# A two-layer transformer block on eight cores: three instruction streams interleaved more finely, and outer products stored in two halves

## The chip, the cores and the metric

The kernel runs on the 8 cores of one Trainium2 chip. Each core works on 16 of the 128 batches, without exchange between cores. The metric is device time in microseconds (us) of the slowest core. All arithmetic is in float32.

## The reference, cut to what matters

Two layers, each attention and then a mixture of experts, on x of shape (128, 32, 128):

```python
x = x + _L0_attn_ref(_L0_cond_ref(x, cond, ...), ...)      # softmax attention with rotary positions
x = x + _L0_ffn_ref(_L0_cond2_ref(x, cond, ...), ...)      # 8 experts, top 2, and a shared one, hidden 256
x = x + _L1_attn_ref(_L1_cond_ref(x, cond, ...), ...)      # below
x = x + _L1_ffn_ref(_L1_cond2_ref(x, cond, ...), ...)      # 8 experts, top 2, hidden 256
```

`_L1_cond_ref` projects every token to `kx`, lets its 16 heads of 8 numbers attend to one another (scores 16x16 per token, softmax, mix), and projects again. `_L1_attn_ref` then runs over the 32 steps of a batch; `h_kk` and `h_kv` are 8x8 per head:

```python
h_kk = fexp * h_kk + einsum('bhi,bhj->bhij', bkt, kt)
h_kv = fexp * h_kv + einsum('bhi,bhj->bhij', bkt, vt)
qs = cg_solve(h_kk + diag_lamb, qt, 30)
ot = einsum('bhi,bhij->bhj', qs, h_kv)
```

The kernel solves these systems directly, by an elimination.

## The kernel before, in words

A core has 512 tokens: 4 tiles of 128, or two chunks (c = 0, 1) of 256. The first part (`attention_phase`) is layer 0's attention. Everything after it is in `mixing_phase`, whose five functions `tensor`, `scalar`, `gpsimd`, `vector` and `sync` write out, for PE, ACT, POOL, DVE and SP, the order of that engine's instructions by hand: `beside` what stands among the attention's turns, `then` what follows. An engine runs its instructions in that order; semaphores (`wait_ge`) order the engines among each other. All of `then` is what the change rewrites.

There are three kinds of work in `then`:

- The mixtures, in units. Units 0 to 17 are mixture 0 (layer 0, chunk 0), 18 to 35 mixture 1 (layer 0, chunk 1), 36 to 51 mixture 2 (layer 1, chunk 0), 52 to 67 mixture 3 (layer 1, chunk 1). A unit is half of an expert: two up products on PE (L907, L908) into one of a ring of three PSUM banks, Silu on ACT (L1293), the multiplication on DVE (`unit_mul`, L1624), and, two units later on PE, the down product (L923). After every second unit ACT scales by the router's weight and POOL adds. ACT's instructions all show as L1286, the helper `copy`. `units.to(n)` emits all units below n that are still to come on that engine; `units.finish(m)` also flushes what mixture m has under way. So a unit's multiplication runs where DVE's own order has its `units.to`.
- Layer 1's attention of a chunk. First over heads: `k_x2T`, `k_xk`, `k_kx`, `k_products` (DVE L1773) and `k_scores` (PE L1032), `k_max` and `k_sub` (L1786, L1790), exponential, `k_sum`, `k_probs`, `k_weighted` (DVE, four products of 1024 elements, L1807) and `k_oT` (PE L1042, the mixing), `k_xo`, `k_y`. Then over steps: `m_project`, the norms of query and key by steps of a root (`m_norm_step`), `m_own_forgets` on POOL, `m_forgets` (PE), `m_span` (DVE, a scan, into the tile of w2, whose weights must be done with), `m_blocks` (ACT, the 128x128 forget matrices, into the tile of w13), `m_added` (DVE L1868, the outer products U0 and U1, each 128x2048), `m_states` (PE L1112: per head a 128x128 block of forgets times 128 numbers of U), `m_keep` (ACT, states out of PSUM), `m_diagonal`, `m_elimination` (DVE, 32 steps of L1901 to L1937), `m_rhs` (L1966), the back substitution (`m_back` L1972, `m_out_of_above` L1978), `m_outputs` (L1984) and `m_summed` (PE L1126), `m_gate` (L1991).
- The way from there to layer 1's mixture: the norm over a head (`s_norm` L1997 to `s_normalize` L2017), `s_ogT`, `s_x3T`, `s_t`, `s_z`, `s_base`, `s_squares` (L2023), `s_zn`, `s_znT`, the router (`s_r1`, `s_logits`, `s_weights`).

Chunk 1's attention needs mixture 1 complete (`k_x2T` waits for POOL's adds); mixture 2 and 3 need `s_znT` of chunk 0 and 1. In PE's order before, the states of chunk 0 stand behind all of mixture 1; those of chunk 1 stand alone; mixture 2 begins after `s_r1(0)`, and its first five units stand before `m_summed(1)`. DVE runs the first unit of mixture 2 during the back substitution of chunk 1.

The operand of `m_states` that streams through PE is read head by head from U_, in which the 16 heads are innermost, so with a step of 16 floats:

```python
U_ = arena([P, NC, ADDED, H1])                                                      # L753
last = nc.tensor.matmul(state[:, h, :], blocks[:, n, first + h]..., U_[:, n, :, first + h],   # L1112
```

Of the kernel before, what the change touches and what calls it, by code (L numbers as in the profile page):

```python
# [23 lines left out]
P = 128  # L24
# [553 lines left out]
NC = 2  # L578
# [44 lines left out]
HALF_HEADS = H1 // 2  # L623
PIECES = 2 * NC
# [55 lines left out]
def mixing_phase(nc, ctx, dram, ps, w, loaded, loaded_early, late, arena, x1, attention, out):  # L680
# [72 lines left out]
    U_ = arena([P, NC, ADDED, H1])  # L753
# [35 lines left out]
    m_pe = [Steps(sem(f"m_pe{c}"), names) for c, names in enumerate(("fb k q v fa0 g gate fa1 st0 st1 st2 st3 osum", "fb k q v g fa0 gate fa1 st0 st1 st2 st3 osum"))]  # L789
    m_act = steps("m_act", "fbt sqk sqq k q v gT gate db0 db1 kept0 kept1 kept2 kept3")  # L790
# [25 lines left out]
    FB_BANK, G_BANK = (ps[:, 6, 0:CH], ps[:, 3, 0:CH]), (ps[:, 3, 0:CH], ps[:, 7, 0:CH])  # L816
    FA_BANKS = (ps[:, 6, :], ps[:, 7, :]), (ps[:, 3, :], ps[:, 7, :])
    STATES = [ps[:, at:at + 2, :].rearrange("p k (h a) -> p (k h) a", h=4) for at in (0, 2)]
# [38 lines left out]
    def pieces(piece):  # L857

        n, first = piece // 2, piece % 2 * HALF_HEADS
        return n, first, STATES[piece % 2]  # L860

# [21 lines left out]
    def tensor(pe):  # L883
        def unit_up(u):
# [121 lines left out]
        def k_x2T(c):  # L1006
# [3 lines left out]
            if c:  # L1010

                pe.wait_ge(*m_act[c - 1].done("q"))
            turned(M_BANK[0], acc0[c]).then_inc(k_pe[c]("x2T"), 1)

        def k_kx(c):
            pe.wait_ge(*k_dve[c].done("xk"))
            if c:

                pe.wait_ge(*m_act[c - 1].done("v"))
            else:  # L1020
                pe.wait_ge(*su_act.done("uw1"))
# [13 lines left out]
        def k_oT(c):  # L1035
            pe.wait_ge(*k_act[c].done("sf1"))
            for n in tiles:
                pe.wait_ge(*k_dve[c].done(f"ap{n}0"))
                for o in range(H1):
                    if o == H1 // 2:  # L1040
                        pe.wait_ge(*k_dve[c].done(f"ap{n}1"))
                    last = nc.tensor.matmul(tile_(M_BANK[0], n), prod[:, (n * H1 + o) * D:(n * H1 + o + 1) * D], ident[:],  # L1042
                                            start=(o == 0), stop=(o == H1 - 1))
            last.then_inc(k_pe[c]("oT"), 1)
# [5 lines left out]
        def m_project(c):  # L1050

            pe.wait_ge(*k_act[c].done("y2T"))
            if c:

                pe.wait_ge(*m_act[c - 1].done(f"kept{PIECES - 1}"))
# [7 lines left out]
        def m_gate_rank(c):  # L1063

            if c == 0:

                pe.wait_ge(scale, END[CHUNKS - 1] // 2)
# [6 lines left out]
        def m_forgets(c, n):  # L1074
# [5 lines left out]
            elif c == 0:  # L1080

# [1354 lines left out]
```

## Time and profile before

| what | value |
|---|---|
| median of 3 runs | 344.61 us (343.62 to 367.82) |
| profiled execution | 345.06 us |
| its span on the slowest core | 342.5 us |
| spans of all cores | 339.7 to 342.5 us |
| mean granted TensorE clock | 0.905 to 0.915 of full speed |
| busy in the span: PE, DVE, ACT, POOL | 259.9, 199.6, 124.6, 56.0 us |

Times in the profile are microseconds from the start of the span, unless marked ns. Engines are PE (TensorE; PEld its weight loads), DVE (VectorE), ACT (ScalarE), POOL (GpSimd), SP. A group reads: line, engine, operation, output <- inputs, shape, count, then busy time and mean ns of one, then the engine's idle time just before and what ended it. PEclk is the granted share of TensorE's full clock. A float32 matmul of the code shows as two records.

### The profile page before, as it was taken

To read this page: it belongs to the slowest core of one execution; us is meant where nothing else is said; L and a number is where in the kernel's file an instruction comes from. 1 tells how busy PE (TensorE), PEld (TensorE's weight loads), DVE (VectorE), ACT (ScalarE), POOL (GpSimd) and SP (SyncE) were. 2 spreads that over 40 slices of the span, in tenths; PEclk is the share of its full clock that TensorE was granted. 3 is DMA by queue.
4 is the path that set the end of the run, shared out by engine and by line. 5 is a ranking of instruction groups with operands and counts; after the bars stand their busy time and mean duration, and the time that the engine had idled before them with its cause. 6 is when DMAs were issued, how large, how long until landed. Compare 5 with 4: busy or idle time off the path is not lost.

```text
span 342.5 us, 5556 instructions; the slowest of 8 cores (339.7 to 342.5 us)
## 1 busy us (share of the span) xinstructions
PE 259.9 (76%) x1711; PEld 210.0 (61%) x1711; DVE 199.6 (58%) x428; ACT 124.6 (36%) x264; POOL 56.0 (16%) x70
## 2 busy tenths in 40 slices
PE   1659879988999778879958925573990738999895
PEld 1324536666789657669828915452970626888794
DVE  0117798895854345491598079889409876533431
ACT  1001352434744842540654330033520124236653
POOL 4013331323112120120220000020000000013123
PEclk9999989999999989989996985968797558999999
DMA  7999910000000003000000000000000000000000
GB/s 181 308 325 245 312 32 2 10 1 4 2 2 0 0 5 57 0 2 0 2 2 0 2 0 0 0 1 2 0 0 0 1 0 2 1 3 0 17 0 16
DMA packets 7672, 13.15 MB, mean 38 GB/s; under 512 B 4071, under 2 KB 6413, under 8 KB 6877
## 3 DMA queue, kind: packets, MB, share of 16 engines
q1 hardware_dynamic: 7645, 12.82, 12.9%
q8 instruction: 14, 0.23, 0.3%
q14 instruction: 13, 0.11, 0.1%
HBM read 12.31 MB, written 0.51 MB: 37 GB/s over the span
## 4 chain that ended last, share of the span: by engine, by line
PE 51%; DVE 23%; issue 15%; ACT 5%; POOL 2%; DMA 1%; DVEq 1%; ACTq 0%; POOLq 0%; SPq 0%
PE ps L1112 8%; PE ps L923 7%; PE ps L907 7%; PE ps L908 6%; PE ps L230 5%; PE ps L1032 2%; PE ps L1126 2%; DVE shared L511 2%; PE ps L1042 2%; DVE shared L1929 2%; DVE shared L458 2%; DVE shared L452 2%; DVE shared L1868 1%; ACT L1286 1%; DMA shared<-start 1%
## 5 line engine op out<-in xcount | busy, mean ns | idle before, releaser
L1624 DVE TENSOR_TENSOR p_hid<-p_sil,ps 128x256 f32<-128x256 f32 x68 | 27.8, 419 | 51.5 <-ACT p_sil L1286 51.0
L1286 ACT ACTIVATE p_sil<-ps 128x256 f32<-128x256 f32 x68 | 25.2, 383 | 54.5 <-PE ps L908 50.2
L1112 PE MATMUL ps<-shared,w_w 128*128 128x128 f32 x128 | 29.0, 398 | 9.4 <-DVE shared L1868 9.4
L1112 PEld LDWEIGHTS ps<-shared,w_w 128*128 128x128 f32 x128 | 26.6, 243 | 11.5 <-issue 10.7
L923 PE MATMUL ps<-w_w,p_hid 128*128 128x128 f32 x144 | 23.9, 295 | 7.8 <-DVE p_hid L1624 7.8
L923 PEld LDWEIGHTS ps<-w_w,p_hid 128*128 128x128 f32 x144 | 22.4, 205 | 11.6 <-issue 10.0
L230 PE MATMUL ps<-shared 128*128 128x512 f32 x48 | 26.8, 692 | 1.0 <-ACT shared L358 0.8
L1042 PE MATMUL ps<-w_ident,shared 128*128 128x128 f32 x128 | 16.6, 295 | 10.3 <-DVE shared L1807 10.3
L1286 ACT ACTIVATE shared<-ps 128x256 f32<-128x256 f32 (+4 forms) x28 | 12.7, 476 | 30.9 <-PE ps L946 10.5
L1042 PEld LDWEIGHTS ps<-w_ident,shared 128*128 128x128 f32 x128 | 16.2, 210 | 10.9 <-issue 10.9
L907 PE MATMUL ps<-p_yT,w_w 128*128 128x256 f32 x72 | 22.8, 400 | 0.0
L1286 ACT ACTIVATE p_scaled<-ps,p_cw 128x128 f32<-128x128 f32 x68 | 21.2, 369 | 4.0 <-PE ps L923 2.9
L908 PE MATMUL ps<-p_yT,w_w 128*128 128x256 f32 x72 | 22.0, 387 | 0.0
L923 PEld LDWEIGHTS ps<-w_w_dn,p_hid 128*128 128x128 f32 x128 | 18.7, 191 | 4.7 <-issue 3.2
L923 PE MATMUL ps<-w_w_dn,p_hid 128*128 128x128 f32 x128 | 19.6, 277 | 2.2 <-DVE p_hid L1624 2.1
L1561 POOL TENSOR_TENSOR p_acc<-p_acc,p_scaled 128x256 f32<-128x256 f32 x16 | 12.5, 780 | 50.8 <-ACT p_scaled L1286 50.5
L907 PE MATMUL ps<-p_xnT,w_w_up 128*128 128x256 f32 x64 | 20.3, 400 | 0.0
L1561 POOL TENSOR_TENSOR p_res<-p_res,p_scaled 128x256 f32<-128x256 f32 x16 | 11.6, 724 | 49.1 <-ACT p_scaled L1286 49.0
L908 PE MATMUL ps<-p_xnT,w_w_up 128*128 128x256 f32 x64 | 19.6, 388 | 0.0
L1286 ACT ACT_TABLE_LOAD x13 | 16.7, 1283 | 6.7 <-PE ps L908 3.5
L230 PEld LDWEIGHTS ps<-shared 128*128 128x128 f32 x48 | 9.3, 212 | 11.3 <-issue 11.0
L908 PEld LDWEIGHTS ps<-p_yT,w_w 128*128 128x128 f32 x72 | 14.2, 197 | 2.1
(234 smaller groups left out, 481.5 us busy)
## 6 DMA issues: line engine op xcount, KB each, us to landing
w_w<-w SPq DMA_DIRECT2D x1, 2304.0 KB
w_w_up<-w_up SPq DMA_DIRECT2D x1, 2048.0 KB
shared<-w_qkv SPq DMA_DIRECT2D x1, 1536.0 KB, 8.9
late<-early_rows SPq DMA_DIRECT2D x1, 1183.0 KB, 13.5
w_w<-w SPq DMA_DIRECT2D x1, 1152.0 KB
w_w_dn<-w_dn SPq DMA_DIRECT2D x1, 1024.0 KB
shared<-w_out SPq DMA_DIRECT2D x1, 512.0 KB, 10.9
shared<-start SPq DMA_DIRECT2D x1, 353.0 KB, 4.0
```

The source lines that it names most:

```text
L230: last = nc.tensor.matmul(bank[:, j * 512:(j + 1) * 512], xnT[:, tile, :], w_qkv[:, part * INNER + j * 512:part * INNER + (j + 1) * 512], ...
L452: nc.vector.tensor_tensor(rc[:, i, :].rearrange("p (h f) -> p h f", f=HD), psum.rearrange("p (h f) -> p h f", f=HD), cos[:].unsqueeze(1).b ...
L458: nc.vector.tensor_tensor(rs[:, i, :].rearrange("p (h f) -> p h f", f=HD)[:, :, out], psum.rearrange("p (h f) -> p h f", f=HD)[:, :, other ...
L511: last = nc.vector.transpose(pbd[rows, :, rows], pr[rows, :, :])
L907: nc.tensor.matmul(bank[:, 0:CH], wa, x_in, start=True, stop=True)
L908: nc.tensor.matmul(bank[:, CH:2 * CH], wb, x_in, start=True, stop=True).then_inc(up, 1)
L923: last = nc.tensor.matmul(tile_(DOWN_BANKS[u // 2 % 2], n), tile_(hid[:, u % RING, :], n), weights, start=(which == 0 and n == 0), stop=(w ...
L1042: last = nc.tensor.matmul(tile_(M_BANK[0], n), prod[:, (n * H1 + o) * D:(n * H1 + o + 1) * D], ident[:], start=(o == 0), stop=(o == H1 - 1))
L1112: last = nc.tensor.matmul(state[:, h, :], blocks[:, n, first + h].rearrange("p b n -> p (b n)"), U_[:, n, :, first + h], start=True, stop= ...
L1286: return nc.scalar.activation(out_, in_, func, **kw)
L1561: tt(total, before, scaled[:, at % 2, :], ALU.add).then_inc(acc, 1)
L1624: tt(hid[:, u % RING, :], sil[:, u % RING, :], UP_BANK[u % RING][:, CH:2 * CH], ALU.mult).then_inc(mul, 1)
```

## The change

All `then` functions are written out anew. What moves against what, by unit number (`units.to`) where a unit decides:

- mixture 0/1 and the first attention of chunk 0: the exponential `f_e0(1)` on ACT after unit 15 -> after unit 20; `k_x2T(0)` on PE after unit 19 -> 18; both `k_scores(0)` after units 21 and 22 -> both after 21; the mixing after unit 30 -> 26, in four pieces; `m_project(0)` after unit 34 -> 28.
- `m_states(0, ...)` on PE behind all of mixture 1 -> first piece before unit 35. Chunk 0's states are now made in eight pieces of 4 heads, in banks 4 and 6, no longer in four of 8 heads; so ACT's `m_keep(0, ...)` are eight. `m_blocks(0, n)` waits for the ups of 26 and 34 units, `m_span(0, n)` for the downs of 22 and 26, since w13 and w2 are still in use.
- on DVE `k_xk(1)` to `k_sub(1)` from before `m_diagonal(0)` -> after it, among the elimination of chunk 0; `m_rhs(0)` and the back substitution of chunk 0 from before U0 of chunk 1 -> after it, beside `m_states(1, ...)`; `s_norm(0)` to `s_normalize(0)` from among the elimination of chunk 1 -> before its `m_diagonal(1)`.
- PE: `m_summed(0)` from behind all four pieces of `m_states(1, ...)` -> between piece 2 and 3. The router of mixture 2 and the multiplications of units 36 to 41 are in DVE's order within the elimination of chunk 1. PE emits units up to 47 before `m_summed(1)` (before: 40), and up to 50 before `s_ogT(1)` (before: 46); `s_znT(1)` comes after the flush of mixture 2.
- POOL: `m_own_forgets(0, ...)` after the adds of units up to 23 (before: after mixture 1).

The outer products, and what reads them:

```diff
-    U_ = arena([P, NC, ADDED, H1])
+    U_ = arena([P, NC, 2, ADDED, H1 // 2])
...
-            for h in range(HALF_HEADS):
-                last = nc.tensor.matmul(state[:, h, :], blocks[:, n, first + h].rearrange("p b n -> p (b n)"), U_[:, n, :, first + h],
+            for h in range(heads):
+                last = nc.tensor.matmul(state[:, h, :], blocks[:, n, first + h].rearrange("p b n -> p (b n)"),
+                                       U_[:, n, (first + h) // (H1 // 2), :, (first + h) % (H1 // 2)],
                                         start=True, stop=True)
...
-            terms = [P, D1, 2 * D1, H1]
-            tt(U_[:, n].rearrange("p (i j) h -> p i j h", i=D1), split_n(bk[c])[:, :, n, :].unsqueeze(2).broadcast_to(terms),
-               split_n(kv[c])[:, :, n, :].unsqueeze(1).broadcast_to(terms), ALU.mult).then_inc(m_dve[c](f"U{n}"), 1)
+            terms = [P, D1, 2 * D1, H1 // 2]
+            for half_ in range(2):
+                heads = slice(half_ * H1 // 2, (half_ + 1) * H1 // 2)
+                last = tt(U_[:, n, half_].rearrange("p (i j) h -> p i j h", i=D1), split_n(bk[c])[:, :, n, heads].unsqueeze(2).broadcast_to(terms),
+                          split_n(kv[c])[:, :, n, heads].unsqueeze(1).broadcast_to(terms), ALU.mult)
+            last.then_inc(m_dve[c](f"U{n}"), 1)
```

PE's new order, and DVE's from `m_key(0)` on, cut:

```diff
+            units.to(18)
+            units.flush(0)
             generated_weights()
+            units.to(19)
             k_x2T(0)
             k_kx(0)
+            units.to(22)
             k_scores(0, 0)
             k_scores(0, 1)
+            units.to(27)
+            k_mix(0, 0, 0)
...
+            units.to(28)
             k_y(0)
+            units.to(29)
             m_project(0)
+            units.to(31)
+            m_gate_rank(0)
             m_forgets(0, 0)
+            m_gate(0)
+            units.to(35)
+            m_forgets(0, 1)
+            m_states(0, 0)
+            units.to(36)
+            m_states(0, 1)
+            m_states(0, 2)
+            units.flush(1)
+            m_states(0, 3)
...
+            m_states(0, 7)
+            k_x2T(1)
+            k_kx(1)
...
```

```diff
+            m_key(0)
+            m_beta_key(0)
+            m_span(0, 0)
+            units.to(33)
+            m_added(0, 0)
+            m_span(0, 1)
+            units.to(36)
+            m_added(0, 1)
+            m_query(0)
+            m_diagonal(0)
+            k_xk(1)
+            k_kx0(1)
+            k_kx(1)
+            next(first, None)
...
+            m_key(1)
+            m_beta_key(1)
+            m_span(1, 0)
+            m_added(1, 0)
+            m_rhs(0)
+            m_span(1, 1)
+            next(back_first, None)
...
+            m_diagonal(1)
+            next(second, None)
...
+            units.to(37)
+            next(second, None)
+            units.to(38)
+            next(second, None)
+            s_weights(0, "kept")
+            units.to(39)
...
```

`next(first)` emits one step of chunk 0's elimination, `next(second)` of chunk 1's, `next(back_first)` one instruction of the back substitution.

## Rows read from the trace of the kernel before

**Rows 1.** Page, chain that ended last, shares by engine
```profile
PE 51%; DVE 23%; issue 15%; ACT 5%; POOL 2%; DMA 1%; DVEq 1%; ACTq 0%; POOLq 0%; SPq 0%
```
**Rows 2.** Busy time of each engine in ten stretches, columns in the first row
```profile
core 7: us, PE busy (x) PEld busy (x) DVE busy (x) ACT busy (x) POOL busy (x), PEclk, DMA share, GB/s
107.00:126.20 19.20, 15.91 (x99) 13.21 (x97) 8.91 (x26) 11.81 (x27) 4.36 (x6) 0.91 0.00 1
126.20:161.10 34.90, 29.23 (x193) 26.41 (x192) 17.55 (x27) 13.14 (x34) 4.50 (x5) 0.95 0.10 15
161.10:200.35 39.25, 32.31 (x178) 28.18 (x177) 21.67 (x35) 18.30 (x41) 4.94 (x6) 0.91 0.00 1
200.35:237.57 37.22, 17.84 (x92) 14.22 (x92) 33.92 (x76) 7.53 (x15) 2.23 (x2) 0.76 0.00 0
237.57:257.37 19.80, 19.03 (x84) 16.85 (x84) 6.45 (x8) 6.54 (x8) 0.00 (x0) 0.85 0.00 1
257.37:278.92 21.55, 6.85 (x36) 5.52 (x36) 18.83 (x50) 2.80 (x8) 0.70 (x1) 0.57 0.00 0
278.92:289.12 10.20, 8.58 (x36) 6.99 (x37) 6.59 (x28) 3.55 (x8) 0.00 (x0) 0.73 0.01 2
289.12:302.20 13.08, 12.19 (x70) 10.77 (x69) 9.16 (x21) 4.46 (x15) 2.17 (x3) 1.00 0.01 3
302.20:315.50 13.30, 13.09 (x94) 11.11 (x94) 3.45 (x11) 6.87 (x22) 3.32 (x5) 1.00 0.00 0
315.50:342.50 27.00, 21.61 (x130) 19.29 (x128) 8.02 (x23) 13.70 (x37) 6.79 (x10) 1.00 0.04 11
```
**Rows 3.** Chain of waits in order of time: start us, us, what
```profile
153.94 7.15 PE ps L1042 x64
...
188.18 1.96 PE ps L1032 x16
190.15 3.48 PE ps L1112 x16
...
237.82 14.41 PE ps L1112 x64
...
331.41 0.45 PE ps L923 x4
...
332.72 0.45 PE ps L923 x4
```
**Rows 4.** Timeline of DVE: start us, us, instruction, idle before it and releaser
```profile
196.60 1.18 DVE L1786 TENSOR_REDUCE shared<-shared 128x32 f32<-128x512 f32 x1 [9.78 <-ACT shared L1286]
...
257.03 0.42 DVE L1991 SCALAR_TENSOR_TENSOR shared<-shared,ps 128x256 f32<-128x256 f32 x1 [13.25 <-PE ps L1126]
```
**Rows 5.** Timeline of all engines, a table load and the matmuls behind it
```profile
118.45 1.28 ACT L1286 ACT_TABLE_LOAD   x1
...
120.97 2.04 PE L923 MATMUL ps<-w_w,p_hid 128*128 128x128 f32 x8 [2.58 <-DVE p_hid L1624]
```
**Rows 6.** Groups of instructions of DVE, by line, shapes kept apart in the first four
```profile
L1868 DVE TENSOR_TENSOR shared<-shared 128x2048 f32<-128x2048 f32 x4 | 9.1, 2280 | 0.1
L1807 DVE TENSOR_TENSOR shared<-shared 128x1024 f32<-128x1024 f32 x8 | 10.1, 1258 | 0.0
L1997 DVE TENSOR_REDUCE shared<-shared 128x32 f32<-128x256 f32 x2 | 1.2, 578 | 0.3 <-ACT shared L1286 0.3
L2023 DVE TENSOR_REDUCE p_ms<-shared 128x2 f32<-128x256 f32 x2 | 0.8, 390 | 0.5 <-ACT shared L1286 0.5
...
L1624 DVE TENSOR_TENSOR p_hid<-p_sil,ps 128x256 f32<-128x256 f32 x68 | 27.8, 418 | 51.5 <-ACT p_sil L1286 51.1 <-PE ps L923 0.4
L1773 DVE TENSOR_TENSOR shared<-shared 128x1152 f32<-128x1152 f32 x4 | 5.3, 1344 | 0.0
L1786 DVE TENSOR_REDUCE shared<-shared 128x32 f32<-128x512 f32 x2 | 2.2, 1108 | 10.7 <-ACT shared L1286 10.7
L1972 DVE TENSOR_TENSOR shared<-late 128x224 f32<-128x224 f32 (+6 forms) x7 | 2.2, 318 | 0.0
```

More of the change, by code:

```diff
@@ L1033, in k_scores, with k_mix @@
             last.then_inc(k_pe[c](f"sc{n}"), 1)
[L1035 to L1044, printed above, removed]
+        def k_mix(c, n, which):
+            if (n, which) == (0, 0):
+                pe.wait_ge(*k_act[c].done("sf1"))
+            pe.wait_ge(*k_dve[c].done(f"ap{n}{which}"))
+            for o in range(which * H1 // 2, (which + 1) * H1 // 2):
+                last = nc.tensor.matmul(tile_(M_BANK[0], n), prod[:, (n * H1 + o) * D:(n * H1 + o + 1) * D], ident[:],
+                                        start=(o == 0), stop=(o == H1 - 1))
+            if (n, which) == (NC - 1, 1):
+                last.then_inc(k_pe[c]("oT"), 1)
         def k_y(c):
@@ L1089, in m_states @@
         def m_states(c, piece):
-            n, first, state = pieces(piece)
-            if piece % 2 == 0:
+            n, first, heads, state = pieces(c, piece)
+            if first == 0:
                 pe.wait_ge(*m_act[c].done(f"db{n}"))
@@ L1248, in then @@
             m_forgets(1, 1)
-            for piece in range(PIECES):
-                m_states(1, piece)
-            s_early(0)
+            m_states(1, 0)
+            m_states(1, 1)
+            m_states(1, 2)
             m_summed(0)
+            m_states(1, 3)
             s_ogT(0)
@@ L1407, in m_keep @@
         def m_keep(c, piece):
-            n, first, state = pieces(piece)
+            n, first, heads, state = pieces(c, piece)
             act.wait_ge(*m_pe[c].done(f"st{piece}"))
@@ L1512, in then @@
             m_blocks(1, 1)
-            for piece in range(PIECES):
-                m_keep(1, piece)
+            m_keep(1, 0)
+            m_keep(1, 1)
             s_square(0)
+            m_keep(1, 2)
+            m_keep(1, 3)
             s_ogT(0)
@@ L2216, in then @@
-            next(second)
-            s_norm_guess(0)
-            next(second)
-            for step in ROOT_STEPS:
-                s_norm_step(0, step)
-                next(second)
-            s_normalize(0)
-            for _ in range(18):
-                next(second)
+            s_norm(0)
+            s_norm_mean(0)
+            s_norm_guess(0)
+            s_norm_step(0, "w0")
+            s_norm_step(0, "a0")
+            s_norm_step(0, "c0")
+            s_norm_step(0, "u0")
+            s_norm_step(0, "w1")
@@ L2248, in then @@
-            m_out_of_above(1, 3)
-            s_weights(0, "over")
-            m_back(1, 2)
-            s_weights(0, "weights")
-            m_out_of_above(1, 2)
-            units.to(G0 + 3)
-            m_back(1, 1)
-            m_out_of_above(1, 1)
+            next(second, None)
+            next(second, None)
+            next(second, None)
+            next(second, None)
+            next(second, None)
+            next(second, None)
+            next(second, None)
+            next(second, None)
@@ new lines, in then @@
+            next(second, None)
+            s_weights(0, "sum")
+            next(second, None)
+            s_weights(0, "over")
+            next(second, None)
+            units.to(40)
+            next(second, None)
+            s_weights(0, "weights")
+            next(second, None)
+            next(second, None)
+            next(second, None)
+            units.to(41)
+            next(second, None)
+            next(second, None)
+            units.to(42)
+            m_rhs(1)
+            next(back_second, None)
```

441 lines of the change are left out of this document (233 added, 208 removed).

## The prediction

> **What bounds the kernel now.** I read the chain of waits by engine first [rows 1]: TensorE (PE) holds 51% of the chain that ended last, VectorE (DVE) 23%, and 15% is "issue", mostly the gap between one DVE instruction and the next that depends on it. So no one engine bounds it; the bound changes by stage. Therefore I cut the span into ten stretches [rows 2], at the events that the diff moves: 126.2 is the start of chunk 0's first attention (x2T), 161.1 the end of its mixing products, 200.35 its `m_diagonal`, 237.57 the end of chunk 1's first outer product U0, 257.37 its `m_diagonal`, 278.92 its `m_rhs`, 289.12 its `m_outputs`, 302.2 its `s_normalize`, 315.5 the first unit of the last mixture. What to see: PE leads in 126 to 200 (29.2 of 34.9 us busy, 32.3 of 39.3), DVE alone in 200 to 238 (33.9 of 37.2), PE alone in 238 to 257 (19.0 of 19.8, DVE 6.5), DVE alone in 257 to 279 (18.8 of 21.6, PE 6.9), and PE to the end. The two engines take turns. That is what interleaving can mend: DVE stands 9.8 and 13.3 us while PE makes the states of chunks 0 and 1 [rows 4].
>
> The states themselves are long [rows 3]: 64 matmul records of chunk 1 take 14.41 us, 225 ns each, 16 in another place 218 ns; the 64 of the mixing, also 128 columns, take 7.15 us, 112 ns each. The code names the difference: the state's moving operand is read with a step of 16 floats (64 bytes). A unit of a mixture has a pitch of 1.31 us, the distance of its down products [rows 3].
>
> **The change, stretch by stretch.** The profiled execution took 345.06 us with a span of 342.5, so 2.5 us lie around the span; the median of the runs is 344.61, the same within 0.5. I keep units at 1.31 us, states at 220 ns a record (14.1 us a chunk), and sum the new order of each engine's queue.
>
> 107 to 126.2 (19.2 us). `f_e0(1)` stood ahead of unit 16 on ACT: its exponential and the Silu after it cost two table loads of 1.28 us, and PE stood 2.58 us [rows 5]. It moves behind unit 20. x2T comes after unit 18, no longer after 19: 1.31. New: 19.2 − 2.6 − 1.3 = 15.3.
>
> 126.2 to 161.1 (34.9). PE emitted units 20 to 30 here, eleven, and now 19 to 26, eight: −3.9. Unit 22 ran between the two score products and the score copies waited for unit 23; both waits go: −2.6. The first mix waited for units beyond its product; it now follows it closely: −2.4. The table loads that left the stretch before lie beside the score matmuls; `f_weights(1)` lies beside the score copies. If that cover were gone: 2.6. New 26.0.
>
> 161.1 to 200.35 (39.3). PE's 32.3 us were five units (6.6), 14.1 for the states, 3.9 for the scores of chunk 1 (two of 1.96, one shown in [rows 3]) and a rest of 7.7. The scores move behind, and of the rest x2T and kx of chunk 1, so that some 6 for y, project, forgets and gates stay. With nine units (11.8) that makes 31.9. PE waits some 4 us: for the norm chain, for U0, and for units 34 and 35, whose Silu now stands behind `m_blocks` and `m_keep(0, 0)` on ACT. New 35.9. Copies of 4 heads (eight for four) lie under the next piece. `m_diagonal(0)` is at 184.1 instead of 200.35. The added waits of `m_blocks` for `up` 26/34 and of `m_span` for `down` 22/26 are met long before: nothing; bound −0/+1.3, one unit.
>
> To U0 of chunk 1 (37.2). DVE-bound, 33.9 busy. It gains what used to be done in the idle time: products 2 × 1.34, maximum 1.1, subtraction 0.9, and xk, kx0, kx at some 0.4 each, as other products of 256 elements: +5.9. The right-hand side (under 1) and the back substitution's seven products (2.2) and seven subtractions (about as much) leave: −5.0 [rows 6]. DVE now waits for the round trip xk, PE, kx0 (+1.3), and with fewer partners some two dozen dependent instructions show their gap. With partners the old stretches show 3.3 us of gaps over 76 instructions and 2.7 over 50, some 0.05 each; I take 0.1 without, +2.6, with bounds 0 and 5. New 42.0.
>
> To `m_diagonal(1)` (19.8). DVE: the 5.0 of back substitution with span, second U, query, outputs (2.4), about 13 us; `m_summed(0)` ends at 15.9; gate and the norm chain follow, 5. PE's pieces 0 to 2 run beneath; piece 3 comes after `m_summed(0)` and ends, copied, at 20.5. New 21.0: the idle 13.3 us are filled, but with work that belonged to the stretches beside.
>
> To `m_rhs(1)` (21.6). The norm steps have left (−2), but `s_squares(0)` now waits some 1.5, the router's ten small instructions (+2) and six unit multiplies (0.34 in the stream, 0.42 alone, +2) come in: 25.0. To `m_outputs(1)` (10.2): the router's part and the wait for Silu's table are gone: 7.2. To `s_normalize(1)` (13.1): `m_summed(1)` as before, but one multiply instead of some seven in the norm chain: 11.1. PE has made units 36 to 47 meanwhile (15.7 us of work in some 20). To the last mixture (13.3, PE 13.1 busy): PE made five units in here and now mostly makes one; the chain ogT to xnT, 9.0, bounds it. The end, 27.0, keeps its 16 units and its stall for tables; the router product moves in: 27.5.
>
> Sum from 107: 15.3 + 26.0 + 35.9 + 42.0 + 21.0 + 25.0 + 7.2 + 11.1 + 9.0 + 27.5 = 220.0, against 235.5: −15.5, so 345.06 − 15.5 = **329.5 us**. SP's and POOL's queues are moved past little: the generated weights start 4 us earlier and are read 16 us after. POOL's forget products now come before the last adds of mixture 1, and x2T of chunk 1, which waits for these, stands behind eight state pieces: off the path.
>
> **The two halves.** The heads' step falls from 64 to 32 bytes in what PE reads. On DVE each outer product of 2.28 us becomes two of 1024 elements: 1.26 × 2 = 2.5, +0.2 each, bound +0.8 if they paid twice that start-up; included in the 42.0. No row shows PE at a step of 32 bytes. Its ends are 218 ns (no gain) and 112 ns (as contiguous); nothing suggests a loss. DVE shows the same kind of penalty at 64 bytes: a reduction of 256 elements takes 578 ns, contiguous 390 [rows 6]. I take 218, the nearest row. The Trainium skill (Advanced Engine Details and Errata, SBUF Cachelines) says that the fast read wants two hits in a 16-byte line. By that rule 32 bytes is as bad as 64 and this half of the change brings nothing, 329.5; were the line 64 bytes, the next case would hold. The 64-byte rows agree with both.
>
> **Rivals.**
> A, the step of 32 bytes restores 112 ns. For it: the penalty is exactly a factor of two, as if one fetch served one element where it could serve two. In chunk 0 the five pieces behind U1 shrink from 1.8 to 0.9 us, −4.5; in chunk 1 they lie under DVE: nothing. 325.0. If all were on the path it would be 13.6, the far end, which the order excludes.
>
> B, in-order coupling eats half. Each unit multiply put into a DVE chain waits for ACT's Silu; over the 68 of before this idle time is 51.5 us, 0.76 each [rows 6]. I charged none in the elimination and back substitution. With 0.76 on each of the twelve multiplies of units 36 to 47: +9.1, 338.6. Against it: three units can be ready before the first multiply.
>
> C, slower: PE's clock. In 257 to 279 the granted clock is 0.57, mostly the 1.2 GHz level, after a wait of PE; it was 0.76 in 200 to 238. If units 36 to 51, now paced by DVE, all ran at 1.2 GHz, 16 × 1.31 = 21 us would be added; with 4 us of slack that is +17, and `m_summed(1)` at that level +3.7: 350.2, slower than before. It decides from about 12 of the 16 units at the lower level (15.7, less the slack, plus 3.7, is the forecast's whole gain). Against: in 289 to 302, with units as dense as before, the clock is 1.00.
>
> **How the numbers follow.** The forecast as summed 0.50 (its own range 325 to 335), A 0.28, B 0.14, C 0.08. A measurement of this kernel can tell about 2%, here 337.7 and 351.5. The forecast and A are faster, 0.78, and 0.04 of B's spread: 0.82. The rest of B and 0.02 of C are within 2%: 0.12; slower 0.06. The range: down 8 from A's 325.0, for stretches in which I charged waits of 4 and 2.6 us that may vanish, 317; up to just beyond B, 340. It leaves out C and tails, 0.16.
>
> **What would show it.** PE's state records at 218 ns (A: 112). `m_diagonal(0)` near 184 and `m_diagonal(1)` near 247; DVE's waits of 9.8 and 13.3 us gone; the stretch to U0 of chunk 1 longer than 37.2. PE's first unit of the last mixture near 299, and the end 27 us after. Wrong if DVE waits for Silu in the second elimination (B), if the granted clock is about one half where units 36 to 51 run (C), or if chunk 0's diagonal comes after 190.

## The result, and the profile after

The changed kernel takes 0.966 of the time before (95% interval 0.957 to 0.975): faster. Ratios and times here and below leave out the executions in which cores of one die had a lower granted clock than the others and the time was longer: three of the first four of this kernel (337.32 to 337.96 us; with them its median is 337.63), two of before's and some of the experiments'. The others took 331.51, 331.88 and 333.81 us. The profiled one took 331.51, with spans of 327.1 to 329.7 us, against 329.5 predicted for an execution whose counterpart of before took 345.06. By the ratio, 345.06 would become 333.3.

The chain that ended last, shares by engine, in the changed kernel's page; it answers to [rows 1]:

```profile
PE 54%; DVE 23%; issue 11%; ACT 7%; POOL 2%; DMA 1%; DVEq 1%; POOLq 0%; ACTq 0%; SPq 0%
```

"Issue" has fallen from 15 to 11%, PE and ACT have risen. Less of the chain is gaps between dependent instructions, and more of it is PE, as the prediction's picture of engines taking turns would have it.

The same ten stretches as [rows 2], cut at the same events (x2T of chunk 0, end of mixing, both diagonals, end of U0 of chunk 1, and so on), in the changed kernel:

```profile
core 0: us, PE busy (x) PEld busy (x) DVE busy (x) ACT busy (x) POOL busy (x), PEclk, DMA share, GB/s
107.00:121.50 14.50, 13.88 (x95) 11.37 (x93) 6.23 (x18) 10.09 (x26) 4.36 (x6) 1.00 0.00 1
121.50:148.22 26.72, 22.96 (x164) 20.80 (x164) 18.54 (x32) 13.34 (x28) 2.49 (x3) 1.00 0.12 20
148.22:183.78 35.56, 33.97 (x174) 27.97 (x172) 17.58 (x34) 18.49 (x46) 7.05 (x8) 1.00 0.00 1
183.78:228.46 44.68, 24.78 (x134) 20.53 (x134) 36.29 (x69) 9.05 (x21) 2.05 (x2) 0.74 0.00 1
228.46:249.29 20.83, 18.71 (x80) 16.70 (x80) 13.47 (x35) 7.51 (x10) 0.00 (x0) 0.90 0.00 0
249.29:273.32 24.03, 19.32 (x89) 15.76 (x90) 19.80 (x56) 7.27 (x19) 1.43 (x2) 0.64 0.00 1
273.32:281.20 7.88, 7.12 (x43) 5.96 (x41) 6.70 (x20) 3.84 (x12) 2.35 (x3) 1.00 0.01 2
281.20:292.30 11.10, 9.04 (x44) 7.08 (x44) 7.33 (x17) 2.50 (x8) 1.45 (x2) 1.00 0.01 1
292.30:302.72 10.42, 8.27 (x55) 6.76 (x55) 1.76 (x5) 3.43 (x11) 0.70 (x1) 0.84 0.00 0
302.72:329.70 26.98, 22.11 (x132) 19.79 (x132) 8.45 (x26) 13.92 (x39) 7.23 (x10) 0.97 0.04 11
```

| stretch | before | predicted | measured |
|---|---|---|---|
| to x2T | 19.2 | 15.3 | 14.5 |
| to the end of mixing | 34.9 | 26.0 | 26.7 |
| to `m_diagonal(0)` | 39.3 | 35.9 | 35.6 |
| to the end of U0 of chunk 1 | 37.2 | 42.0 | 44.7 |
| to `m_diagonal(1)` | 19.8 | 21.0 | 20.8 |
| to `m_rhs(1)` | 21.6 | 25.0 | 24.0 |
| to `m_outputs(1)` | 10.2 | 7.2 | 7.9 |
| to `s_normalize(1)` | 13.1 | 11.1 | 11.1 |
| to the last mixture | 13.3 | 9.0 | 10.4 |
| to the end | 27.0 | 27.5 | 27.0 |
| sum | 235.5 | 220.0 | 222.7 |

The fourth line is where the sum missed most, by 2.7 us, and the ninth next, by 1.4; the others miss by 1.0 at most and add up to 1.4 us less than forecast. The time around the span fell from 2.5 to 1.8 us, which was no term of the sum; so the span is 2.7 us over its forecast and the execution 2.0. The chain of waits shows the long PE runs, with start, duration and records; these answer to [rows 3]:

```profile
141.00 7.38 PE ps L1047 x64
...
173.60 9.34 PE ps L1109 x40
...
229.36 11.53 PE ps L1109 x48
```

L1109 is now the states. 9.34 / 40 is 233 ns a record and 11.53 / 48 is 240, against 218 to 225 before; the higher number of each pair contains a longer first record, and from there on the records start 233 ns apart in this trace and 218 in that of before. At a step of 32 bytes the states are not faster, and not even equal. L1047, the contiguous mixing, is 115 ns. Rival A, which had the step of 32 bytes read at full rate, is out.

DVE's timeline, with the waits (in brackets) that matter; it answers to [rows 4]:

```profile
183.78 0.43 DVE L1929 TENSOR_TENSOR late<-late,p_lam 128x256 f32<-128x256 f32 x1 [7.96 <-ACT late L1300]
186.31 0.42 DVE L1791 TENSOR_TENSOR shared<-ps,p_demod_tok 128x256 f32<-128x256 f32 x1 [1.56 <-PE ps L947]
...
197.28 1.01 DVE L1814 TENSOR_REDUCE shared<-shared 128x32 f32<-128x512 f32 x1 [1.31 <-ACT shared L1300]
...
244.52 0.42 DVE L2033 SCALAR_TENSOR_TENSOR shared<-shared,ps 128x256 f32<-128x256 f32 x1 [4.46 <-PE ps L1124]
...
256.76 0.42 DVE L2065 TENSOR_REDUCE p_ms<-shared 128x2 f32<-128x256 f32 x1 [2.23 <-ACT shared L1300]
...
298.79 0.42 DVE L2065 TENSOR_REDUCE p_ms<-shared 128x2 f32<-128x256 f32 x1 [6.49 <-ACT shared L1300]
```

The waits of 9.78 and 13.25 us are gone, but two smaller ones stand in their places: 7.96 at chunk 0's diagonal, while PE makes its last state pieces, and 4.46 at chunk 0's gate. Behind the first stand the 1.56 and 1.31 us of chunk 1's attention, which has just started from nothing. The groups of the unit multiply and of the outer products, of DVE, answer to [rows 6]:

```profile
L1652 DVE TENSOR_TENSOR p_hid<-p_sil,ps 128x256 f32<-128x256 f32 x68 | 27.5, 416 | 30.9 <-ACT p_sil L1300 28.6 <-PE ps L929 2.2
L1898 DVE TENSOR_TENSOR shared<-shared 128x1024 f32<-128x1024 f32 x8 | 9.9, 1282 | 0.0
```

Idle time before the 68 multiplies fell from 51.5 to 30.9 us. The outer products take 9.9 us instead of 9.1, the +0.2 a pair of the forecast.

### The profile page after: what moved, and what is told of

The parts are those of the page before. It is cut to its first block, busy times and chain, and to the rows that moved or that the text cites. A ratio compares the mean times of both kernels' runs of the same rounds, so it can differ in the third digit from the quotient of the medians.

```text
span 329.7 us, 5579 instructions; the slowest of 8 cores (327.1 to 329.7 us)
## 1 busy us (share of the span) xinstructions
PE 263.1 (80%) x1711; PEld 210.5 (64%) x1711; DVE 201.1 (61%) x432; ACT 125.5 (38%) x268; POOL 56.2 (17%) x70
## 4 chain that ended last, share of the span: by engine, by line
PE 54%; DVE 23%; issue 11%; ACT 7%; POOL 2%; DMA 1%; DVEq 1%; POOLq 0%; ACTq 0%; SPq 0%
PE ps L1109 8%; PE ps L929 6%; PE ps L913 5%; PE ps L914 5%; PE ps L1047 5%; PE ps L230 5%; PE ps L1038 3%; PE ps L1124 2%; ACT shared L1300 2%; DVE shared L458 2%; DVE shared L452 2%; PE ps L947 2%; DVE shared L511 1%; ACT L1300 1%; DVE p_hid L1652 1%
## 5 line engine op out<-in xcount | busy, mean ns | idle before, releaser
L1652 DVE TENSOR_TENSOR p_hid<-p_sil,ps 128x256 f32<-128x256 f32 x68 | 27.5, 416 | 30.9 <-ACT p_sil L1300 28.6
L1109 PE MATMUL ps<-shared,w_w 128*128 128x128 f32 x128 | 30.9, 414 | 5.4 <-ACT w_w L1300 5.4
L1109 PEld LDWEIGHTS ps<-shared,w_w 128*128 128x128 f32 x128 | 26.4, 218 | 9.8 <-issue 7.2
L230 PE MATMUL ps<-shared 128*128 128x512 f32 x48 | 26.1, 677 | 1.0 <-ACT shared L358 0.8
L929 PEld LDWEIGHTS ps<-w_w,p_hid 128*128 128x128 f32 x144 | 20.8, 191 | 7.3 <-issue 6.0
L929 PE MATMUL ps<-w_w,p_hid 128*128 128x128 f32 x144 | 22.2, 279 | 3.3 <-DVE p_hid L1652 3.1
L1047 PE MATMUL ps<-w_ident,shared 128*128 128x128 f32 x128 | 16.5, 295 | 9.5 <-DVE shared L1835 9.5
L1047 PEld LDWEIGHTS ps<-w_ident,shared 128*128 128x128 f32 x128 | 16.2, 211 | 9.8 <-issue 9.8
L913 PE MATMUL ps<-p_yT,w_w 128*128 128x256 f32 x72 | 22.1, 388 | 0.0
L913 PE MATMUL ps<-p_xnT,w_w_up 128*128 128x256 f32 x64 | 20.9, 410 | 0.8 <-ACT p_xnT L1300 0.8
L914 PE MATMUL ps<-p_yT,w_w 128*128 128x256 f32 x72 | 21.4, 379 | 0.0
L914 PE MATMUL ps<-p_xnT,w_w_up 128*128 128x256 f32 x64 | 20.3, 401 | 0.0
L1585 POOL TENSOR_TENSOR p_res<-p_res,p_scaled 128x256 f32<-128x256 f32 x16 | 11.8, 735 | 48.8 <-ACT p_scaled L1300 48.6
```

The costliest lines, as they stand in the source:

```text
L230: last = nc.tensor.matmul(bank[:, j * 512:(j + 1) * 512], xnT[:, tile, :], w_qkv[:, part * INNER + j * 512:part * INNER + (j + 1) * 512], ...
L913: nc.tensor.matmul(bank[:, 0:CH], wa, x_in, start=True, stop=True)
L914: nc.tensor.matmul(bank[:, CH:2 * CH], wb, x_in, start=True, stop=True).then_inc(up, 1)
L929: last = nc.tensor.matmul(tile_(DOWN_BANKS[u // 2 % 2], n), tile_(hid[:, u % RING, :], n), weights, start=(which == 0 and n == 0), stop=(w ...
L1585: tt(total, before, scaled[:, at % 2, :], ALU.add).then_inc(acc, 1)
L1652: tt(hid[:, u % RING, :], sil[:, u % RING, :], UP_BANK[u % RING][:, CH:2 * CH], ALU.mult).then_inc(mul, 1)
```

## The experiments

Ratios are to the kernel before, run on the same chip in the same job. "The changed kernel" stands for the one above (0.966).

**1. PE's price of a step, by itself.** The kernel before with 13 rows of 16 extra matmuls (32 records each) at the end of PE's order, all with the same weights and a moving operand of 128 floats read with steps of 1, 2, 3, 4, 8, 16, 32 and back; nothing else runs then, and nothing reads their results.

```diff
+            many = w_up.rearrange("p e h -> p (e h)")
+            for _ in range(16):
+                nc.tensor.matmul(ps[:, 0, 0:P], ident[:], many[:, 0:P * 1:1], start=True, stop=True)
...
+                nc.tensor.matmul(ps[:, 0, 0:P], ident[:], many[:, 0:P * 32:32], start=True, stop=True)
...
```

> The kernel before, with groups of 16 extra float32 matmuls of 128 columns behind its last unit, which read a loaded weight tile with steps of 1, 2, 3, 4, 8, 16, 32 and back to 1 floats; their output is not used. Theory 1 (from the changed kernel's trace, where the state records have a pitch of 233 ns at a step of 8 floats against 218 ns at 16 before): steps of 8, 16 and 32 all lie near 218 to 235 ns a record, and 8 is not faster than 16. Rival (the fetch serves 64 bytes): 8 lies near 112 ns. Where the fast pitch ends decides the size of a fetch: with a 16-byte line 1 and 2 lie at 107 to 112 ns, 3 between, 4 at about twice.

The chain of waits of this kernel, one row a step; from L1281 to L1291 the steps are 2, 3, 4, 8, 16, 32, and then back from 16 to 1 at L1303:

```profile
344.31 3.63 PE ps L1281 x32
347.94 5.54 PE ps L1283 x32
353.48 7.33 PE ps L1285 x32
360.81 7.46 PE ps L1287 x32
368.27 6.97 PE ps L1289 x32
375.24 7.04 PE ps L1291 x32
...
413.22 3.57 PE ps L1303 x32
```

Divided by 32: 112 ns at a step of 1, 113 at 2, 173 at 3, 229 at 4, 233 at 8, 218 at 16, 220 at 32; the rows on the way back give the same within 0.01 us. (The very first row, at a step of 1, has a longer first record and takes 3.81 us.) So a step of 2 floats, 8 bytes, is free, one of 4 floats, 16 bytes, doubles the time, and a step of 8 floats costs 7% more than one of 16. The Trainium skill (Advanced Engine Details and Errata, SBUF Cachelines) has lines of 16 bytes of which two accesses must hit the same one for full rate. The trace agrees: steps of 1 and 2 floats have full rate, 4 and more don't, and 3 lies between.

**2. The new order without the halves.** One product over 16 heads again, step 16.

```diff
-    U_ = arena([P, NC, 2, ADDED, H1 // 2])
+    U_ = arena([P, NC, ADDED, H1])
...
-                                       U_[:, n, (first + h) // (H1 // 2), :, (first + h) % (H1 // 2)],
+                                       U_[:, n, :, first + h],
```

> The changed kernel with the outer products as before (one product of 2048 elements, heads innermost, step of 16 floats for TensorE); the order stays. If the halves bring nothing: state records back at 218 ns, which shortens the 8 pieces of chunk 0 by at most 0.9 us and chunk 1's last piece by 0.25, and each product takes 2.28 instead of 2.35 us; the span is 0 to 1.5 us shorter than the changed kernel's 329.7, the ratio to before at or just under 0.966. Rival, the halves carry part of the gain: the span is at least 2 us longer, 332 or more.

Measured: 0.968 (0.962 to 0.974), times of 330.42 to 334.35 us. The states are back at 218 ns (8.74 us for 40 records), the diagonals stand at 182.25 and 247.03, 1.5 and 2.3 us earlier, but the intervals of the two ratios overlap. The order alone carries the gain. The eight cores of the two profiles tell more than the ratio: in the mean over them the diagonals are 0.9 and 1.5 us earlier here than in the changed kernel. Behind chunk 1's gate, where no state is made any more, the changed kernel's cores need 41.9 to 43.3 us to the end and this one's 41.9 to 45.6, the longer ones at lower granted clocks (the last section comes back to this). The slowest core makes the time, so the little that the halves cost doesn't show in it.

**3. The halves without the new order.** The kernel before with the changed layout, product and operand alone (the second diff of the section on the change).

> The kernel before with only the storing in halves. If the halves bring nothing: 343 to 346 us, ratio 1.00 to 1.01: 48 records that are on the path in each chunk at 233 instead of 218 ns make 1 us a chunk, and two products of 1024 cost 0.2 more than one of 2048 four times, of which two on the path. Rival: ratio under 0.99.

Measured: 1.0057 (1.0038 to 1.0076), a median of 346.25 us. Its chain of waits has the 64 records of chunk 1's states:

```profile
238.94 15.27 PE ps L1112 x64
```

15.27 against 14.41 [rows 3]: 239 ns a record. Chunk 0's 64 records take 15.26 us in all against 14.27. The eight smaller products cost 9.4 us, no more than 0.3 above the four. The halves alone are a small loss, and nearly all of it is PE's.

**4. Contiguous for PE.** The heads outermost, so that PE reads 128 floats in a row and DVE writes with a step of 128.

```diff
-    U_ = arena([P, NC, 2, ADDED, H1 // 2])
+    U_ = arena([P, NC, H1, ADDED])
```

> The changed kernel with U stored head by head, so that TensorE reads 128 contiguous floats and VectorE writes with a step of 128 floats. If the step is what makes the state records slow: records at 112 ns, the last pieces of chunk 0 end 5 us earlier; in chunk 1 only the piece behind the sum shrinks, by 1.8 us of which VectorE's norm chain hides about 1. If VectorE writes such steps at its full rate the span falls by 5 to 6 us, to 324; if it pays for the step as it does for reads (its reduction at 64 bytes took 578 instead of 390 ns) each product takes 3.5 to 4 us instead of 2.35 and gives some 4 us back: 327 to 329. Rival (the long records come from the stationary blocks or from PSUM): records stay at 218 or more.

Measured: 0.975 (0.971 to 0.979), 335.27 us. The slowest core's span is 334.5 us, where the first theory had 324 or 327 to 329. DVE's group of the outer products, and the spans of three of the eight cores:

```profile
L1896 DVE TENSOR_TENSOR shared<-shared 128x2048 f32<-128x2048 f32 x4 | 15.3, 3822 | 0.0
core 0: 328.5 us, clock 0.914
core 1: 333.5 us, clock 0.903
core 6: 334.5 us, clock 0.858
```

3822 ns against 2280 [rows 6]: DVE pays 1.5 us on each product, 6.2 in all, while PE's state records start 112 ns apart on core 0. The two prices nearly cancel, as the second branch of the theory had it. On the six cores that are not at 0.86, chunk 1's gate stands at 282.4 to 284.9, even some 1.5 us ahead of the changed kernel's. The long times go with the granted clock of the slowest cores: cores 0 and 1 are 1.1 us apart at that gate, and then core 0 needs 44.7 us to the end and core 1 48.6. In the other three executions, too, the cores with some 333 us have a mean clock of 0.90, and those with 326 to 330 one of 0.91 to 0.93. So this run shows the price of DVE's writes, but not that they make the kernel slower than the changed one.

**5. Pairs of heads.** The layout between the two: PE reads with a step of 2 floats, DVE writes runs of 2, in one product.

```diff
-    U_ = arena([P, NC, 2, ADDED, H1 // 2])
+    U_ = arena([P, NC, H1 // 2, ADDED, 2])
...
-                                       U_[:, n, (first + h) // (H1 // 2), :, (first + h) % (H1 // 2)],
+                                       U_[:, n, (first + h) // 2, :, (first + h) % 2],
...
+            terms = [P, D1, 2 * D1, H1 // 2, 2]
+            pair = lambda ap: ap.rearrange("p j (g h) -> p j g h", h=2)
+            tt(U_[:, n].rearrange("p g (i j) h -> p i j g h", i=D1), pair(split_n(bk[c])[:, :, n, :]).unsqueeze(2).broadcast_to(terms),
```

> The changed kernel with U stored in eight pairs of heads, so that TensorE reads with a step of 2 floats; one product of VectorE again, which writes runs of 2 floats at a distance of 256. By the extra matmuls of the probe (113 ns a record at 2 floats, 173 at 3, 229 at 4, 233 at 8) the state records fall from 233 to 112 or 113 ns. Theory 1 (two floats of a fetch are enough for TensorE; VectorE pays nothing for runs of 2): products stay at 2.3 us, chunk 0's diagonal comes 4 to 5 us earlier, the span is 5 us under the changed kernel's 329.7. Rival (VectorE pays as with steps of 128 floats, 3.8 us a product): three products on the path cost 4.5 more, and the span stays within 2 us of 329.7.

Measured: 0.943 (0.942 to 0.945), 325.48 us. Its groups on DVE and PE, and chunk 0's diagonal in DVE's timeline:

```profile
L1897 DVE TENSOR_TENSOR shared<-shared 128x2048 f32<-128x2048 f32 x4 | 9.1, 2285 | 0.0
L1109 PE MATMUL ps<-shared,w_w 128*128 128x128 f32 x128 | 18.5, 300 | 7.9 <-ACT w_w L1300 5.4 <-ACT late L1300 1.3 <-DVE shared L1897 1.2
179.67 0.43 DVE L1927 TENSOR_TENSOR late<-late,p_lam 128x256 f32<-128x256 f32 x1 [4.33 <-ACT late L1300]
```

The products cost what they cost before, 2285 ns, and PE's states are busy for 18.5 us, 30.9 in the changed kernel. (A mean of 300 ns is the length of overlapping records, not their pitch.) The diagonals are 4.1 and 6.0 us earlier. So the idea behind rival A was sound and its mechanism real: the full rate is there, at 8 bytes and not at 32, and it is worth some 6 us by the second diagonal, some 8 by the two ratios.

**6. Chunk 1's first products early.** This aims at the stretch that missed: on top of the one-product kernel, x2T and kx of chunk 1 get banks of their own (0 and 1), stand among PE's last state pieces, and DVE does `k_xk(1)` to `k_products(1, 1)` in its wait for chunk 0's diagonal.

```diff
+            k_xk(1)
+            k_kx0(1)
+            k_kx(1)
+            k_products(1, 0)
+            k_products(1, 1)
             m_diagonal(0)
-            k_xk(1)
-            k_kx0(1)
-            k_kx(1)
             next(first, None)
             next(first, None)
-            k_products(1, 0)
-            k_products(1, 1)
```

> The changed order with one product per U (step of 16 floats) and chunk 1's x2T, key projection and score products moved ahead of chunk 0's diagonal, into banks 0 and 1, which the ups of mixture 1 no longer use. Theory 1 (the stretch from chunk 0's diagonal to U0 of chunk 1 is bound by VectorE, which before it stands 8 us waiting for the last states): the 2.6 us of products, 1.2 of the others and the round trip of 1.6 us fall into that wait; the stretch shrinks from 44.7 to about 38.5 and the span by 5 to 6 us against e_one_product's 328.3, to 323. Rival (TensorE bound, or the norm chain and its partners set the stretch): under 2 us.

Measured: 0.948 (0.944 to 0.953), 325.41 to 328.19 us. DVE's timeline:

```profile
182.88 0.43 DVE L1929 TENSOR_TENSOR late<-late,p_lam 128x256 f32<-128x256 f32 x1
...
218.60 2.27 DVE L1899 TENSOR_TENSOR shared<-shared 128x2048 f32<-128x2048 f32 x1
```

The diagonal is there at 182.88 without a wait, and U0 of chunk 1 ends at 220.87: 38.0 us, where the changed kernel needs 44.7 and the one-product kernel 44.6. The 6.7 us are more than the 2.7 by which the forecast missed: most of this work was in the sum, but the idle time just ahead of it, which could have held it, was not.

**7. Back substitution first.** The changed kernel, with chunk 0's whole back substitution ahead of U0 and U1 of chunk 1 on DVE, as before.

```diff
-            m_span(1, 0)
-            m_added(1, 0)
             m_rhs(0)
...
+            m_span(1, 0)
+            m_added(1, 0)
+            m_span(1, 1)
+            m_added(1, 1)
+            m_query(1)
```

> The changed kernel with chunk 0's right-hand side and its 14 back substitution instructions back in front of span and U0 of chunk 1 on VectorE; nothing else moves. Theory 1 (they fill the wait for chunk 1's states): U0 of chunk 1 comes 5 us later, VectorE stands about 6 us longer while TensorE makes the states, and chunk 1's diagonal comes 3 to 5 us later; span 332.5 to 335. Rival (the states of chunk 1 end late anyway, behind the sum): diagonal within 1 us.

DVE's timeline of this kernel:

```profile
249.92 0.42 DVE L2033 SCALAR_TENSOR_TENSOR shared<-shared,ps 128x256 f32<-128x256 f32 x1 [9.98 <-PE ps L1124]
254.69 0.42 DVE L1929 TENSOR_TENSOR shared<-shared,p_lam 128x256 f32<-128x256 f32 x1
```

Chunk 1's diagonal comes 5.4 us later than 249.29, and DVE waits 9.98 us for PE instead of 4.46. The one execution took 335.89 us. So it is this part of the order that hides the back substitution beside the states.

**8. Units after the elimination.** The changed kernel, with the multiplications of units 36 to 41 behind chunk 1's elimination on DVE.

```diff
-            units.to(37)
             next(second, None)
-            units.to(38)
             next(second, None)
...
```

> The changed kernel with the multiplications of units 36 to 41 taken out of chunk 1's elimination on VectorE; they follow in the back substitution. Theory 1 (TensorE must have made 12 units before the sum of chunk 1, 15.7 us of work, so it needs them early): the elimination ends some 2 us earlier, but TensorE, which stands after three ups, reaches the sum 4 to 6 us later; span 333 to 336. Rival (the interleaving only costs VectorE its 2 us): span 1 to 2 us shorter than 329.7.

DVE's timeline of it, right behind the elimination:

```profile
277.76 0.42 DVE L1652 TENSOR_TENSOR p_hid<-p_sil,ps 128x256 f32<-128x256 f32 x1 [3.29 <-ACT p_sil L1300]
280.32 0.42 DVE L1652 TENSOR_TENSOR p_hid<-p_sil,ps 128x256 f32<-128x256 f32 x1 [2.14 <-ACT p_sil L1300]
281.99 0.42 DVE L1652 TENSOR_TENSOR p_hid<-p_sil,ps 128x256 f32<-128x256 f32 x1 [1.25 <-ACT p_sil L1300]
283.30 0.42 DVE L1652 TENSOR_TENSOR p_hid<-p_sil,ps 128x256 f32<-128x256 f32 x1 [0.89 <-ACT p_sil L1300]
...
289.30 2.73 DVE L2026 TENSOR_TENSOR shared<-shared 128x1024 f32<-128x1024 f32 x2
```

`m_diagonal(1)` stays at 249.16, `m_outputs(1)` goes from 281.20 to 289.30, 8.1 us, and the four waits above sum to 7.6. The ring of three holds three units, and each unit beyond them is a round trip of PE, ACT and DVE. This is rival B's price; in the changed kernel's own elimination no multiply of a unit waits at all. The one execution took 338.85 us, 7.3 more than the changed kernel's, and its span, 336.9, is above the 333 to 336 that were expected.

**9. The router's exponential back among the units.** The changed kernel with `f_e0(1)` on ACT after unit 15 again, and `f_logits(1)` on DVE after unit 15.

```diff
             units.to(12)
             softplus()
+            units.to(16)
+            f_e0(1)
             units.to(18)
...
             units.to(21)
-            f_e0(1)
```

> The changed kernel with mixture 1's router exponential back ahead of unit 16 (and its logits ahead of unit 17 on VectorE). Theory 1, its two table loads of 1.28 us are paid by TensorE where they stand among the units and are free beside the score products: x2T of chunk 0 comes 2.6 us later than 121.5 and everything behind it too, 334 to 334.5 us in an execution like the 331.5 us one (ratio to the kernel before 0.974). Theory 2, the ring of three hides a pair of table loads here as well: 331 to 332 us, x2T within 0.7 us of 121.5.

Measured: 0.975 (0.972 to 0.978), 335.68 to 336.02 us. PE's timeline around it, and the window behind the wait:

```profile
121.39 2.05 PE L929 MATMUL ps<-w_w,p_hid 128*128 128x128 f32 x8 [3.09 <-DVE p_hid L1653]
...
127.11 0.55 PE L952 MATMUL ps<-w_ident,p_acc 128*128 128x128 f32 x2
```

```profile
core 3: us, PE busy (x) PEld busy (x) DVE busy (x) ACT busy (x) POOL busy (x), PEclk, DMA share, GB/s
121.39:127.11 5.72, 5.72 (x28) 3.38 (x29) 0.42 (x1) 2.14 (x6) 2.05 (x3) 0.50 0.00 0
```

x2T (L952) stands at 127.11 instead of 121.50, 5.6 us later and not 2.6. PE waits 3.09 us (1.57 of it ACT's own wait for the logits, which this edit places badly), and behind the wait the granted clock is 0.50, the level of 1.2 GHz: the 5.72 us of busy PE there would be an estimated 2.9 at full clock. Both theories had one price only, the wait; a stall of PE has a second here, the half clock behind it. The kernel before paid it too:

```profile
120.97:124.50 3.53, 3.53 (x14) 3.27 (x15) 2.56 (x9) 1.09 (x4) 1.82 (x3) 0.58 0.02 7
147.67:151.00 3.33, 3.33 (x12) 2.97 (x13) 3.12 (x4) 0.40 (x2) 0.57 (x1) 0.52 0.02 5
```

These are the windows behind its two waits of 2.58 us [rows 5] and 2.68 us. Some 1.1 of the 5.6 us are recovered later, as 336.02 against 331.51 shows.

**10. Chunk 0's sum behind all states.** The changed kernel with `m_summed(0)` on PE behind the fourth piece.

```diff
-            m_summed(0)
             m_states(1, 3)
+            m_summed(0)
```

> The changed kernel with chunk 0's summed outputs on TensorE behind all four state pieces of chunk 1 again, not between the third and the fourth. Theory 1, VectorE's wait of 4.46 us before chunk 0's gate is the end of that stretch, so the fourth piece (3.9 us) is added to it: gate at 248.4, chunk 1's diagonal near 253.0 instead of 249.3, 335 to 335.5 us. Theory 2, the stretch is set by TensorE's sum of work and its order matters little, since the fourth piece's copy then comes earlier and elimination could start before the norm: 331.5 to 333 us.

DVE's timeline of it:

```profile
248.19 0.42 DVE L2033 SCALAR_TENSOR_TENSOR shared<-shared,ps 128x256 f32<-128x256 f32 x1 [8.17 <-PE ps L1124]
...
252.90 0.42 DVE L1929 TENSOR_TENSOR shared<-shared,p_lam 128x256 f32<-128x256 f32 x1
```

The gate waits 8.17 us instead of 4.46, and the diagonal stands at 252.90, as the first theory had it (253.0). On each of the eight cores of this run, whatever its clock, the way from chunk 0's diagonal to chunk 1's is 68.6 to 69.5 us, against 65.1 to 65.8 in the changed kernel, so this order costs some 3 to 4 us there. The ratio is 0.975 (0.970 to 0.980), some 3 us above the changed kernel by the two ratios; their intervals overlap a little.

**11. Pairs and early products together.** Experiments 5 and 6 in one kernel, the pairs' layout in place of the single product's.

> Both gains in one kernel: outer products stored by pairs of heads (PE reads them at a step of 8 bytes, near 113 ns a record) and chunk 1's x2T, kx and score products taken ahead of chunk 0's diagonal. Theory 1, the two work on different waits (the pairs on PE's state pieces, the early products on DVE's idle time after chunk 0's diagonal), so they add up: from the one-product kernel's 333.7 us, less 8.2 (pairs: 325.5) and less 5.8 (early: 327.9), gives 319.7 us, a ratio of 0.93; chunk 0's diagonal at 179 to 180 and the stretch from there to the end of U0(1) at 38.0. Theory 2, both fill the same idle time of DVE: with shorter state pieces DVE has nothing to put the early products beside, the diagonal of chunk 0 stays near 183 and the time between 323 and 325.5 us, no better than the pairs alone.

Measured: **0.935 (0.932 to 0.938)**, 321.69 to 322.81 us, the best of all. DVE's timeline at chunk 0's diagonal:

```profile
182.60 0.42 DVE L1930 TENSOR_TENSOR late<-late,p_lam 128x256 f32<-128x256 f32 x1
```

It lies between the theories. The diagonal comes 2.9 us later than the pairs' 179.67, since the products no longer fit in the 4.33 us that DVE waited there; the stretch behind it is 39.2 us instead of 44.6. U0 of chunk 1 is 2.5 us earlier and the whole 3.5 (321.94 against 325.48). The idle time of one engine can be spent only once: the pairs took half of the room that the early products had filled.

## Why the prediction came out as it did

The forecast was 329.5 us, 15.5 less than the 345.06 of the profile before. The counterpart took 331.51, 13.5 less, and by the ratio it is 11.7 less (8.6 to 14.9). The sign, the mechanism of the order and the range hold; some two to four microseconds of the gain are missing. Several stretches came out by terms that missed in opposite directions, and that is luck; the steps show where.

- **To x2T (15.3, measured 14.5) and to the mixing's end (26.0, 26.7).** Together 41.3 against 41.2, but not by the terms. The working took off 7.6 us of PE's waits (2.6, 2.6, 2.4) and 5.2 of units. PE's idle time in the two stretches fell by 4.6 us (from 9.0 to 4.4), and its busy time by 8.3 (from 45.1 to 36.8). The four units that left are 5.2 of that. The other 3.1 are what the half clock behind the two waits had cost, estimated from the windows in experiment 9 (0.42 of 3.53 and 0.48 of 3.33 us): the granted clock rose from 0.91 and 0.95 to 1.00. I had put the clock at nothing, and the waits 3.0 us too high.
- **To the diagonal (35.9, 35.6).** `m_diagonal(0)` is at 183.78, predicted 184.1. Here too the sum is better than its terms: PE was busy for 33.97 us, not 31.9, and idle for 1.6, not 4. The states' 233 ns instead of 220 are 0.8 of the 2.1 us of busy time; the rest is open.
- **To U0 of chunk 1 (42.0, 44.7): the step that was mis-sized.** The working had DVE busy for 33.9 + 5.9 − 5.0 = 34.8 us, and it was busy for 36.3; idle were 7.2 in the sum and 8.4 measured. I had counted one new wait, the round trip before kx0 (1.3, measured 1.56). The maximum also waits for the scores (1.31), and four later links of the attention wait 0.34 to 0.66 each, 2.1 together. The short gaps, where I had added 2.6 us to the old 3.3, came to 3.4 in all. That DVE stood 7.96 us just ahead was no term of mine; experiment 6 shows that this work, moved there, brings the stretch to 38.0. The 1.5 us of extra busy time are mostly overlap that was lost. Added up one by one, DVE's instructions in the stretch take 37.7 us before and 38.9 after, 1.3 more, near the +0.9 of the working. But where neighbours don't depend on each other their records overlap, by 3.7 us in all before and by only 2.6 after.
- **To `m_diagonal(1)` (21.0, 20.8).** Right. Experiments 7 and 10 price its two parts at 5.4 and 3.6 us, each alone.
- **To `m_rhs(1)` (25.0, 24.0), `m_outputs(1)` (7.2, 7.9), `s_normalize(1)` (11.1, 11.1).** Near enough. I had put 1.5 us on `s_squares(0)`, and it waits 2.23.
- **To the last mixture (9.0, 10.4).** The chain bounds it as said. But DVE waits 6.49 us for it [the row at 298.79], and PE, with few units left beside it, has a granted clock of 0.84 there, where I had taken the rows of before, at 1.00.
- **The halves.** The working kept 220 ns where the kernel has 233 to 240, and the choice of the 64-byte end rather than the 112 ns was right. "Nothing suggests a loss" was not: the step of 32 bytes is 7% slower than that of 64. Experiment 3 puts the loss at 0.4 to 0.8% of the kernel's time; the ratio of experiment 2 is too wide to tell, and its diagonals say 0.9 and 1.5 us.
- **The rivals.** A is out by the rows of L1109. B is out: no multiply of the second elimination waits; its price is real if the units bunch (experiment 8). C is out as a whole: 249 to 273 has a clock of 0.64, but only the first three of units 36 to 51 start in the part that is at 0.50, up to 266, and 273 to 292 has 1.00.

## What to carry to other kernels

Before an innermost size is chosen, measure what each of its two users pays for the step: here PE reads float32 at full rate with a step of up to 2, DVE writes runs of 2 at no cost, and the layout that suits both is neither the one before nor the half of it. When work is moved behind an event, look for idle time just ahead of that event: an engine that waits 8 us and then begins a fresh chain is an order that stops one step short. And price a stall of PE twice, once for the wait and once for the clock behind it, unless what follows is bound by its reads (next section). Where the time is that of the slowest of eight cores, compare kernels core by core, up to a common event, before a small difference is put down to the change.

## What the runs showed of the hardware that was not expected

A step of 8 floats is slower for PE than one of 16 or 32 (233 ns against 218 and 220 a record), in the extra matmuls on an otherwise idle core as in the states; nothing here says why.

A matmul that is bound by its strided reads doesn't feel the half clock. In the kernel before, chunk 1's states begin at a granted clock of 0.50 (237.82 to 241.00) and have 1.00 from 245 to 252; the records start 218 ns apart in both. With the step of 32 bytes, in the changed kernel, they start 233 ns apart at 0.51 (229.5 to 232.5) and at 1.00 (236.0 to 240.5). Contiguous records (the mixing of the kernel before, L1042) start 213 ns apart at 0.50 (209.2 to 212.6) and 112 at 1.00 (the row at 153.94 of [rows 3]). So with the pairs the clock matters again: the first 20 of chunk 1's state records there start 213 ns apart, at 0.50, and the later ones 113.

The same program on the same chip in the same execution can differ from core to core, and the difference goes with PE's clock. In the early-products kernel (experiment 6) core 0 has a span of 318.6 us and core 6 one of 326.2. They reach chunk 1's gate within 1.0 us of each other. From there to the end three cores need 41.9 to 42.0 us, two 44.7 and three 48.6, with mean clocks over the whole span of 0.949 to 0.950, 0.923 and 0.907 to 0.911. Windows of the two cores:

```profile
core 0: us, PE busy (x) PEld busy (x) DVE busy (x) ACT busy (x) POOL busy (x), PEclk, DMA share, GB/s
...
290.00:300.00 10.00, 8.61 (x52) 7.46 (x52) 3.93 (x16) 6.89 (x16) 1.80 (x3) 1.00 0.05 13
```

```profile
core 6: us, PE busy (x) PEld busy (x) DVE busy (x) ACT busy (x) POOL busy (x), PEclk, DMA share, GB/s
...
290.00:300.00 10.00, 9.18 (x31) 7.67 (x31) 2.53 (x9) 3.09 (x11) 2.14 (x3) 0.50 0.05 13
```

Core 6 is as busy, at half the clock, and issues 31 records where core 0 issues 52. The time is that of the slowest core, so a stretch that stands at the edge costs what its unluckiest core pays.
